# A vision-transformer block on one core: the start of the embedding, the first normalisations and the rounding of the query and key weights are shared out anew

## The diff under test

- Embedding: the first chunk's weights (256 of 848 columns) are rounded by DVE while ACT rounds its tokens. The lower parts of chunks 0 to 3 come in two pieces, weights and tokens, and the passes with the weights' lower part go in front of those with the tokens' lower part. Four chunks instead of three are passed for all tiles. The last chunk is rounded in two pieces.
- First normalisation: DVE computes the first tile's from the bank in one instruction; the others stay with ACT. The lower parts of the value weights go to GpSimd (first 128 rows) and DVE (second), in another order. The values' banks, and the order of values and transposes, change.
- Pairs: for pairs 2 to 7 ACT rounds the weights and GpSimd only subtracts. The keys of the next pair come ahead of the sums. Six of the third pair's passes go ahead of the second pair's scores. The sums of magnitudes for the ternary weights, the matmul that adds them up and the ternary steps come later.
- Output and feed-forward part: small changes of order (transposes, copies, the last down passes), and four buffers of relu outputs instead of three.

```diff
-EARLY = 3
+EARLY = 4
 
 WARM = 7
 
-RELUS = 3
-TOGETHER = (1, PAIRS - 1)
-TILE_AFTER = {1: 2, 4: 3, 5: 4}
-COPY_AFTER = {1: 2, 3: 3, 4: 4}
+RELUS = 4
+TILE_AFTER = {1: 2, 4: 3, 6: 4}
+COPY_AFTER = {1: 2, 3: 3, 5: 4}
...
-        V_BANK = [(B[5], B[2], B[3], B[4])[n % 4] for n in range(2 * NT)]
-        TOTAL = B[0][:, 40:42]
+        V_BANK = [B[n] for n in (5, 0, 1, 2, 3, 4, 5, 2, 3, 4)]
+        TOTAL = B[5][:, 0:2]
...
+            values_weights_lo(0)
             inverse_root(0, rs0)
             inverse_root(1, rs0)
-            values_weights_lo(1, 0)
-            inverse_root(2, rs0)
-            values_weights_lo(1, 1)
-            inverse_root(3, rs0)
-            inverse_root(4, rs0)
+            values_weights_lo(1)
+            for i in range(2, NT):
+                inverse_root(i, rs0)
...
                 src = wqk_sb[:, j * KD * 256:(j + 1) * KD * 256]
-                if j >= 2:
-                    pool.wait_ge(proj_done, 4 * (j - 1))
-                pool.tensor_copy(wqk_hi[par][:, :], src).then_inc(wqh_done, 1)
-                pool.wait_ge(wqh_done, j + 1)
+                if j < 2:
+                    pool.tensor_copy(wqk_hi[par][:, :], src).then_inc(wqh_done, 1)
+                    pool.wait_ge(wqh_done, j + 1)
+                else:
+                    pool.wait_ge(wqh_late, j - 1)
                 pool.tensor_tensor(wqk_lo[par][:, :], src, wqk_hi[par][:, :].bitcast(F32),
...
             for j in range(PAIRS):
+                if j < 2:
+                    split_pair(j + 2, j % 2)
                 for h in range(2):
                     differences(j, h)
-                if j < PAIRS - 2:
-                    if j == 0:
-                        pool.wait_ge(ld_wqk, 16)
+                if 2 <= j < PAIRS - 2:
                     split_pair(j + 2, j % 2)
+                if j == 6:
+                    out_weights_lo(3)
                 for h in range(2):
                     divided(j, h)
-                if 2 <= j < 6:
-                    out_weights_lo(j - 2)
+                if j in (2, 4, 5):
+                    out_weights_lo((2, 4, 5).index(j))
...
-            inputs_hi(0, 0, PIECE)
+            inputs_hi(0, DIM, PIECE)
             inputs_hi(0, PIECE, XWC)
-            for k in range(1, KP):
+            for k in range(1, KP - 1):
                 inputs_hi(k, 0, XWC)
+            inputs_hi(KP - 1, 0, PIECE)
+            inputs_hi(KP - 1, PIECE, XWC)
             act.wait_ge(ld_small, 16)
             act.wait_ge(filled, 5)
             act.activation(first[0:FIRST, :], first_sb[:, :], ACT.Copy).then_inc(fh_done, 1)
-            for k in range(KD):
+            def values_weights_hi(k):
                 act.wait_ge(ld_wv[k], 16)
                 act.activation(wv_hi[:, k, :], wv_sb[:, k, :], ACT.Copy).then_inc(wvh_done, 1)
+
+            values_weights_hi(0)
             embedded(0)
+            values_weights_hi(1)
             embedded(1)
-            normalised0(0)
             transposed_hi(act, 0)
-            embedded(2)
             normalised0(1)
             transposed_hi(act, 1)
+            embedded(2)
+            values_out(0)
+            values_out(1)
+            normalised0(2)
             embedded(3)
-            normalised0(2)
-            values_out(0)
+            transposed_hi(act, 2)
             embedded(4)
-            transposed_hi(act, 2)
+            values_out(2)
             normalised0(3)
-            values_out(1)
             normalised0(4)
-            values_out(2)
             transposed_hi(act, 3)
             values_out(3)
             transposed_hi(act, 4)
...
+            def pair_hi(j):
+
+                act.wait_ge(ld_wqk, 16)
+                act.wait_ge(proj_done, 4 * (j - 1))
+                act.activation(wqk_hi[j % 2][:, :], wqk_sb[:, j * KD * 256:(j + 1) * KD * 256],
+                               ACT.Copy).then_inc(wqh_late, 1)
...
+                if 1 <= j < PAIRS - 2:
+                    pair_hi(j + 2)
                 for c in range(2):
                     if j == 0:
                         exponentials(j, c)
                     if j < PAIRS - 1:
                         queries(j + 1, c)
                 for h in range(2):
-                    if j >= 1 and not (j in TOGETHER and h):
+                    if j >= 1:
                         transposed(j - 1, h)
-                    if j in TOGETHER and not h:
-                        transposed(j - 1, 1)
+                for h in range(2):
                     if 1 <= j < PAIRS:
...
             def inputs_lo(k, his, a, b):
-                dve.wait_ge(xwh_done, his)
+                if his:
+                    dve.wait_ge(xwh_done, his)
                 dve.tensor_tensor(xw_lo[:, k, a:b], xw_sb[:, k, a:b], xw_hi[:, k, a:b].bitcast(F32),
                                   ALU.subtract).then_inc(xw_ready, 1)
 
-            inputs_lo(0, 1, 0, PIECE)
-            inputs_lo(0, 2, PIECE, XWC)
-            for k in range(1, KP - 1):
+            dve.wait_ge(ld_xw[0], 16)
+            dve.tensor_copy(xw_hi[:, 0, 0:DIM], xw_sb[:, 0, 0:DIM]).then_inc(weights0_done, 1)
+            dve.wait_ge(weights0_done, 1)
+            inputs_lo(0, 0, 0, DIM)
+            inputs_lo(0, 2, DIM, XWC)
+            for k in range(1, EARLY):
+                inputs_lo(k, k + 2, 0, DIM)
+                inputs_lo(k, k + 2, DIM, XWC)
+            for k in range(EARLY, KP - 1):
                 inputs_lo(k, k + 2, 0, XWC)
             inputs_lo(KP - 1, KP + 1, 0, PIECE)
             dve.wait_ge(fh_done, 1)
             dve.tensor_tensor(first[64:64 + FIRST, :], first_sb[:, :], first[0:FIRST, :].bitcast(F32),
                               ALU.subtract).then_inc(first_ready, 1)
-            inputs_lo(KP - 1, KP + 1, PIECE, XWC)
-
-            def values_weights_lo(half, k):
+            inputs_lo(KP - 1, KP + 2, PIECE, XWC)
...
-                if i < NT:
+                if i == 0:
+                    dve.wait_ge(h_ready, 1)
+                    dve.tensor_scalar(xn[0:n, t, :], B[0][0:n, 0:DIM], mv[0:n, t, 0:1], w,
+                                      ALU.subtract, ALU.mult).then_inc(xn_first, 1)
+                elif i < NT:
...
             together(variance0(0))
-            values_weights_lo(0, 0)
             together(variance0(1), refine0(0))
-            values_weights_lo(0, 1)
+            together(refine0(1))
+            transposed_lo(0)
+            values_weights_lo(0)
             together(variance0(2))
-            transposed_lo(0)
-            together(refine0(1))
-            together(refine0(2), variance0(3))
+            values_weights_lo(1)
             transposed_lo(1)
-            together(variance0(4), refine0(3))
+            together(variance0(3), refine0(2))
+            together(variance0(4))
+            transposed_lo(2)
+            together(refine0(3))
             together(refine0(4))
-            transposed_lo(2)
-            sum_of_magnitudes(0)
             transposed_lo(3)
             transposed_lo(4)
+            sum_of_magnitudes(0)
             for h in range(2):
-                dve.wait_ge(h_ready, h + 1)
+                dve.wait_ge(v_ready, h + 2)
                 dve.memset(S_BANK[h][:, :], 0.0).then_inc(zeros_ready, 1)
-            sum_of_magnitudes(1)
...
+            sum_of_magnitudes(1)
+
+            def gates():
+                dve.wait_ge(total_done, 1)
...
+                if j == PAIRS - 1:
+                    attended_lo(j - 2, 0)
                 masked_scores(j, 0)
                 masked_scores(j, 1)
+                if j == PAIRS - 1:
+                    attended_lo(j - 2, 1)
                 largest(j, 0)
                 largest(j, 1)
-                if j >= 2:
+                if 2 <= j < PAIRS - 1:
                     attended_lo(j - 2, 0)
                     attended_lo(j - 2, 1)
-                if j < 2:
-                    next(signs)
                 for h in range(2):
+                    if 0 < j < PAIRS - 1:
+                        keys(j + 1, h)
                     sums(j, h)
                     inverse_sums(j, h)
-                    if 0 < j < PAIRS - 1:
-                        keys(j + 1, h)
                 if j == 0:
                     keys(1, 0)
                     keys(1, 1)
-                if j != 1 and j < 6:
+                    gates()
+                if 2 <= j < 7:
                     next(signs)
-            for j in (PAIRS - 2, PAIRS - 1):
-                attended_lo(j, 0)
-                attended_lo(j, 1)
+            attended_lo(PAIRS - 2, 0)
+            attended_lo(PAIRS - 2, 1)
+            for _ in signs:
+                pass
+            attended_lo(PAIRS - 1, 0)
+            attended_lo(PAIRS - 1, 1)
...
+            pe.wait_ge(weights0_done, 1)
             pe.wait_ge(xwh_done, 1)
             embed(0, 0, (0,))
             pe.wait_ge(xwh_done, 2)
@@ -871,23 +912,25 @@
             pe.wait_ge(xw_ready, 1)
             for i in range(NT):
                 embed(i, 0, (1,))
```

(139 more changed lines are left out.)

## What the kernel has to compute

```python
h = tok(x)                                  # patches (768) @ W.T + b, a class token, + pos_embed
n = layernorm(h)                            # eps 1e-5
q, k, v = n @ W_Q + b_Q, n @ W_K + b_K, n @ W_V + b_V       # 16 heads x 64
s = where(tril, q @ k.T / 8, -1e5)
h = h + softmax(s) @ v @ W_O + b_O
def quantize(W): return clip(round(W / (mean(abs(W)) + 1e-5)), -1, 1)
n = layernorm(h)
h = h + relu(n @ quantize(W1) + b1) @ quantize(W2) + b2     # 256 -> 1024 -> 256
```

## Where the time went without the edit

| what | value |
|---|---|
| time, median of 3 runs | 122.14 us (121.73 to 122.38) |
| the profiled execution's own time | 122.2 us |
| its span | 120.2 us |
| TensorE busy | 114.8 us |
| DVE busy | 85.8 us |
| GpSimd busy | 68.6 us |
| ACT busy | 64.0 us |
| granted TensorE clock, mean | 0.999 |

### Its profile

How to read it: one execution, slowest core, us unless ns; L and a number is a source line. 1 busy time by engine, 2 the same in 40 slices (tenths; PEclk the granted TensorE clock), 3 DMA queues, 4 the chain that set the end, 5 groups by cost and what they waited for, 6 DMA issues and landing times.

```text
span 120.2 us, 4218 instructions
## 1 busy us (share of the span) xinstructions
PE 114.8 (95%) x1735; PEld 106.2 (88%) x1735; DVE 85.8 (71%) x215; ACT 64.0 (53%) x141; POOL 68.6 (57%) x97
## 2 busy tenths in 40 slices
PE   6989999999999999999999999999999999999990
PEld 6768997789877899999999999999999998999990
DVE  0649987879895898779797979777037898215382
ACT  4368845965035435566666665555230138986740
POOL 6100177399208839799999999646001147899000
PEclk9999999999999999999999999999999999999999
DMA  3899999984556530000000000000000000000014
GB/s 120 262 384 408 423 426 427 421 298 91 121 147 130 134 109 0 5 0 5 5 0 5 5 0 5 5 0 8 0 5 0 0 5 0 0 0 0 5 44 158
DMA packets 3946, 12.52 MB, mean 104 GB/s; under 512 B 914, under 2 KB 1545, under 8 KB 3416
## 3 DMA queue, kind: packets, MB, share of 16 engines
q1 hardware_dynamic: 3730, 11.78, 27.6%
q10 hardware_dynamic: 198, 0.47, 2.0%
HBM read 9.21 MB, written 0.61 MB: 82 GB/s over the span
## 4 chain that ended last, share of the span: by engine, by line
PE 86%; DMA 7%; SPq 2%; DVE 1%; issue 1%; ACT 1%; DVEq 0%
PE bank L942 23%; PE bank L1021 12%; PE bank L857 12%; PE bank L1080 8%; PE bank L1000 7%; PE bank L1065 7%; DMA xw_sb<-in_xw 7%; PE bank L984 5%; PE bank L970 5%; PE bank L823 4%; PE bank L835 2%; SPq L255 2%; ACT xw_hi L441 1%; PE bank L896 1%; DVE xw_lo L577 0%
## 5 line engine op out<-in xcount | busy, mean ns | idle before, releaser
L315 POOL TENSOR_TENSOR rs<-ve,power 128x1 f32<-128x1 f32 (+1 forms) x10 | 6.2, 621 | 27.1 <-DVE ve L607 27.1
L942 PE MATMUL bank<-xn_hi,wqk_hi 128*128 128x296 f32 x64 | 20.4, 319 | 0.0
L942 PE MATMUL bank<-xn_lo,wqk_hi 128*128 128x296 f32 x64 | 19.1, 299 | 0.0
L942 PE MATMUL bank<-xn_hi,wqk_lo 128*128 128x296 f32 x64 | 19.1, 299 | 0.0
L354 POOL TENSOR_TENSOR SM<-SM,top 128x296 f32<-128x296 f32 x16 | 12.0, 770 | 10.5 <-DVE top L733 10.5
L479 ACT ACTIVATE qk<-bank,cols 128x296 f32<-128x296 f32 x16 | 8.1, 508 | 10.5 <-PE bank L942 10.5
L359 POOL TENSOR_TENSOR probs<-probs,rinv 128x296 f32<-128x296 f32 x16 | 12.6, 806 | 1.6 <-DVE rinv L744 1.6
L942 PEld LDWEIGHTS bank<-xn_hi,wqk_hi 128*128 128x128 f32 x64 | 12.0, 188 | 0.6
L857 PE MATMUL bank<-wv_split,xn_hi 128*128 128x512 f32 (+1 forms) x40 | 12.5, 407 | 0.0
L942 PEld LDWEIGHTS bank<-xn_lo,wqk_hi 128*128 128x128 f32 x64 | 12.1, 189 | 0.1
L942 PEld LDWEIGHTS bank<-xn_hi,wqk_lo 128*128 128x128 f32 x64 | 12.0, 188 | 0.0
(11 more groups left out here) (90 smaller groups left out, 330.2 us busy)
## 6 DMA issues: line engine op xcount, KB each, us to landing
xw_sb<-in_xw SPq DMA_DIRECT2D x6, 424.0 KB, 6.3
w_sb<-in_w SPq DMA_DIRECT2D x2, 1024.0 KB, 10.9
wqk_sb<-in_wqk SPq DMA_DIRECT2D x1, 1536.0 KB, 15.3
Vc<-Vt SPq DMA_DIRECT2D x11, 128.0 KB
wv_sb<-in_wv SPq DMA_DIRECT2D x2, 512.0 KB, 7.0
wo_sb<-in_wo SPq DMA_DIRECT2D x1, 1024.0 KB, 18.0
wqk_sb<-in_wqk SPq DMA_DIRECT2D x1, 512.0 KB, 8.1
out<-late SPq DMA_DIRECT2D x4, 128.0 KB, 1.7
```

The lines of the kernel that those rows point to most:

```text
L942: last = mm(J_BANK[half][:, 0:HALF], a[:, w], b[:, k, tok], start=(m == 0), stop=(m == len(terms) - 1))
```

## On the chip

New time over old: 1.006, so slower.

| kernel | median | range | runs |
|---|---|---|---|
| before | 121.87 us | 121.46 to 122.47 | 20 |
| changed | 123.53 us | 121.73 to 124.63 | 20 |

The medians stand as 123.53 / 121.87 = 1.014. In seven of the changed kernel's executions the mean granted clock of TensorE was 0.996 or more and the time 121.7 to 123.2 us (median 122.19); in thirteen the clock was 0.982 to 0.986 and the time 123.4 to 124.6 us (median 123.78). The ratio of the executions that count as fast ones, which leaves out ten of these thirteen, is 1.006, with a 95% interval of 1.0031 to 1.0089. The change makes the kernel slower, by less than 2%; the forecast was 1.4 us faster.

The account below looks back on a forecast made before the run. The prediction took TensorE to bound the kernel, busy for 114.8 of 120.2 us. Gains of 0.7 (start), 0.5 (second pair's scores) and 0.2 us (small waits) sum to 1.4 us, from 122.14 to 120.7 us, range 119.9 to 121.8.

Parts of the forecast that it names:

- TensorE's pace bounds the kernel: Whole kernel: TensorE is busy for 114.8 of 120.2 us, so only time in which its passes stand further apart can be won.
- Lower parts of the weights first, and a fourth chunk ahead of the tile loop: Embedding start: 0.55 us plus 0.4 to 0.6; value passes at about 17.4, gaining 0.8 us, 0.7 left at the projections.
- The forecast end of the embedding: Embedding: with both start waits gone it would end near 16.7 instead of 18.2, but the first tile's normalisation becomes the limit.
- Six projection passes ahead of the second pair's scores: Second pair's scores: passes put in front of their wait for keys, with the restart beside it, give 0.5 us.
- The next pair's keys ahead of the sums: Pairs: with ACT rounding the pairs, keys ahead of sums may save 0.2 us of small waits.
- ACT's rounding of the pairs' weights is harmless: Pairs: rounding adds 0.6 us a pair to ACT, 53% busy, and takes as much from GpSimd.
- The sum of 1.4 us: Whole kernel: 0.7 (start) + 0.5 (second pair's scores) + 0.2 (small waits), from 122.14 to 120.7 us; chance of faster 0.77.
- the orders of the feed-forward part change nothing that TensorE waits for: Feed-forward part: the changed orders affect no wait of TensorE; no gain or loss counted.
- The slower outcome that it named: Value passes after 18.20 by GpSimd's subtraction, six pairs each 0.2 us late by ACT's rounding: 123.2 us; chance of slower 0.08.

## Review

### Why the prediction was wrong: one DVE instruction held off by a GpSimd that had become too well fed

**The outcome and its cause.** The changed kernel took 123.53 us against 121.87 us for the kernel before. What its first parts had gained, 1.28 us by the third pair and still 0.64 us at the first up passes, was lost in the feed-forward part, and more with it: DVE's normalisation of the last tile took 3.02 us instead of 0.95, since GpSimd ran five subtractions back to back (the lower parts of the feed-forward activations) and DVE's instruction came to its end only 0.16 us behind the last of them. TensorE, whose order is fixed, stood for 1.88 us at that tile's transposes. In thirteen of 20 executions its mean granted clock was lower, 0.982 to 0.986; in the profiled one it fell to 0.50 (1.2 GHz) from about 105.3 to 108.6 us, and four passes of 336 columns took 1.12 us there instead of 0.62. These thirteen had a median of 123.78 us and the seven others 122.19 us, so the lower clock goes with 1.6 us, and without it the changed kernel still did not beat the one before. That the clock falls for the stop is inferred: it followed it in the profile, and in the 30 executions of the five kernels whose profile has no such stop the clock was never below 0.996. That GpSimd is the cause is shown by a kernel in which it waits, ahead of its second subtraction, until DVE is done: the instruction took 0.41 us, and the kernel 120.29 us, 1.5 us less than the kernel before beside it (121.78 us).

**Two edits had to meet.** The fourth relu buffer lets ACT run ahead, so GpSimd had no gap between the five: with three buffers, all else as changed, GpSimd had a gap of 0.27 us, in which DVE got its turn, and the kernel took 121.05 us. The other edit is the place of the first two tiles' transposes among the last output tile's passes: with four buffers it alone moved the time at which DVE's instruction begins. It began 0.61 to 0.62 us after GpSimd's first subtraction (the offset) in both kernels in which it took 3.0 us, and 0.79 us after it in both in which GpSimd's run was also unbroken and it took 0.8 us. In the first pair that is 0.08 us ahead of the start of GpSimd's second subtraction, in the second pair 0.09 to 0.10 us behind it. An offset of 0.62 us does harm only without a gap: the kernel before had it too, and there the instruction ended behind two subtractions, in GpSimd's gap of 0.26 us. With the transposes put back the changed kernel took 120.40 us; the kernel before with the change's feed-forward edits alone (four buffers, new orders) took 121.65 us, as fast as without them, and with the moved transposes added 123.65 us. Neither edit brought the 3 us instruction without the other.

**It was a circle.** ACT's order has the copy of the last tile's transposes ahead of the rounding of its sixth relu, which GpSimd's sixth subtraction needs. TensorE could not make these transposes without DVE, so ACT stood, so GpSimd ran out of work after five subtractions, and only then did DVE come through. ACT's wait of 1.64 us for these transposes and the gap of 1.66 us on GpSimd behind its run are this stop. This is read from the program's order and the trace; no kernel varied ACT's order alone.

**The length of the block and the clock.** In the changed kernel the DVE instruction ended behind five subtractions of some 0.7 us each. The Trainium skill, in SBUF — State Buffer, Who interferes with whom, has DVE's two-port modes, which a `tensor_scalar` can enter, contend with GpSimd for one pair of ports, "Whoever issues first gets the shared pair for the whole instruction". By that rule the DVE instruction would wait for the end of the one subtraction that was running, of about 0.7 us in all; the trace agrees in the kernels in which it took 0.8 us, and differs in the changed one, where it was passed over by four more. The measurement decides. That the port is what the two engines contend for was not shown here; that GpSimd's subtractions hold the instruction off was. The profiled clock stood at 1.00 and 0.50. The Trainium skill, in TensorE: Matmul & The Clock Gate, What's actually happening, has two levels, 1.2 and 2.4 GHz, set by how busy the array was; the trace agrees on the levels, with 0.50 and 1.00 granted.

**Point by point.**

- That TensorE's pace bounds the kernel and only its waits can be won: right. It was busy for 116.1 of 122.9 us.
- Lower parts of the weights first, and a fourth chunk ahead of the tile loop: right. The waits at the second chunk are gone. The value passes were forecast for 17.4 and began at 17.52 instead of 18.20; a gain of 0.8 us was named and 0.68 measured, with DVE's first normalisation, behind GpSimd's subtraction of 1.29 us and the power, as the limit, as forecast. The projections began 0.73 us earlier (27.05 against 27.78), forecast 0.7. The forecast end of the embedding, 16.7 instead of 18.2, does not follow from its own two terms, 0.55 us and 0.4 to 0.6 us; the last embedding pass began at 17.24 instead of 18.09. As the normalisation was taken for the limit, the sum did not use it.
- Six projection passes ahead of the second pair's scores: the wait is gone. Of the 0.5 us forecast some 0.3 was gained: the row of 0.54 us that the term was read from is DVE's own instruction, while TensorE's idle time there was 0.29 us. The changed kernel's lead grew from 0.73 to 1.05 us by the first pair's attended values (45.80 against 46.85).
- The next pair's keys ahead of the sums, 0.2 us: the lead grew by 0.23 to 1.28 us, and the third pair's scores, which took 1.07 us before with a stop behind DVE's last keys, took 0.85 us, so right. That ACT's rounding of the pairs' weights is harmless: nothing that TensorE waited for was ended by it.
- The sum of 1.4 us: it is about what the change is worth without the long DVE instruction, as 121.78 - 120.29 = 1.5 us with GpSimd's wait added and 122.17 - 120.40 = 1.8 us with the two transposes put back. That it comes so near is in part luck: the term of 0.5 us was too large by 0.2 us, and the kernel with GpSimd's wait was ahead by 1.03 us, not 0.73, already when its projections began (26.75 against 27.78).
- The step that failed is the sentence that the orders of the feed-forward part change nothing that TensorE waits for. The fourth buffer and the moved transposes had no term in the sum. The kernel before has no wait there, and the changed one has 1.88 us, behind it 1.6 us of lower clock in thirteen of 20 executions. A fourth buffer does not only take waits away: it feeds GpSimd faster, and in the kernel before the last normalisation already took 0.95 us instead of 0.41, beside two subtractions. That row was the warning: the forecast priced the waits that fall away and not what a GpSimd without gaps would hold off.
- The slower outcome that it named, 123.2 us by a late first power and pair rounding ahead of the queries, did not happen, although 123.53 us lies near it: the value passes were not late, and TensorE waited for no query. The agreement is chance.

**What stays open.** Why an offset of 0.62 us loses every following turn and one of 0.79 us only the running one was not settled; no kernel varied the offset finely. Nor was the fourth buffer tried without the new order of the feed-forward part's transposes and copies, which puts the last copy one relu later. The stop of TensorE was seen in the one profiled execution of each kernel, and why the clock falls behind it in some executions and not in others stays open. In the changed kernel TensorE also had two gaps of 0.24 and 0.28 us in the attention stage, with no releaser; its lead fell from 1.28 to 0.64 us between the third pair and the first up passes (97.28 against 97.92), partly by them, partly by a wait of 0.3 us for the transposed probabilities of a late pair, which GpSimd's division, 1.09 us instead of 0.69, ended. The kernel with GpSimd's wait has this wait of 0.3 us as well, but not the two gaps, with the same attention code, so the gaps are not a steady part of the change's price; their cause was not looked for.

### What to carry to other kernels

A buffer more for a producer can slow a kernel: here it took away the gaps of a side engine in which another one got its turn. Before such an edit, look in the old profile for an instruction that takes much longer than its like (0.95 us against 0.41 here), ask which engine's run it ends with, and whether that run grows; if it feeds the bounding engine, let the side engine wait for it, as one wait here brought 3.2 us, of which 1.9 us at the full clock. And where a fixed order ties TensorE, ACT and GpSimd in a circle, a block can last until the circle runs dry, and a lower clock can come on top.

### What the runs showed of the hardware

- A DVE `tensor_scalar` of 80 x 256 fp32, from SBUF to SBUF, took 0.41 us where GpSimd started no instruction beside it and 3.02 us beside five unbroken GpSimd `tensor_tensor` of 0.7 us each. Whether it came through after the running one or after all of them went with the offset of its start: 0.79 us after the run's begin (0.09 to 0.10 us behind the start of the second) gave 0.79 and 0.80 us, 0.61 and 0.62 us (0.08 us ahead of that start) gave 3.01 and 3.02 us.
- A gap of 0.26 to 0.27 us between two of GpSimd's instructions was enough for it: with the offset of 0.62 us it then took 0.95 us.
- The clock was lower in thirteen of 20 executions of the changed kernel and in one of four of the kernel before with the two edits. The profiled execution of either has a stop of TensorE of 1.9 us: in the first the clock fell to 0.50 behind it, in the second it stayed at 1.00. Where it was lower, the time was 1.6 us more in the median in the changed kernel (123.78 against 122.19 us) and 1.5 to 2.0 us more in the other (125.24 us against 123.25 to 123.72).
